# Feed-forward stage of a ViT block: token scales without the deviation, groups prepared one tile further ahead, centring on ScalarE, four first tiles and last adds on VectorE, two bank pairs for up

## The chip, the core and the metric

One Trainium2 chip, of which the kernel uses one core. Engines are TensorE (PE; PEld is its weight load), VectorE (DVE), ScalarE (ACT), GpSimd (POOL) and SyncE (SP, which issues the DMAs). The metric is device time in microseconds of one execution.

## What is computed

16 images of 3x256x256 go through a gradient filter (which leaves a map `h` of 16x256x256), a convolution over the tokens with a residual add, and a feed-forward block with a second residual add. Only the last is changed:

```
xn   = (h - mean) / sqrt(var + 1e-5)                    # per token, over 256 channels
act_quant(x): s = 127 / max(max|x|, 1e-5);  clip(round(x * s)) / s     # per token
gate = silu(act_quant(xn) @ Wg');  up = act_quant(xn) @ Wu'     # 256 -> 1024, W' ternary weights
h    = h + act_quant(gate * up) @ Wd'                    # 1024 -> 256
```

## The kernel before

Every engine has its own hand-written program; semaphores order them. Until about 199 us the kernel makes the map and the convolution; the change leaves that alone but for one small sum over the down weights. The feed-forward stage handles 32 tiles (n = 0..31) of 128 tokens by 256 channels, in 4 groups of 8 (`GT`); tile n is `(r, c)` with n = 8r + c.

The norm of a group, before its tiles can start: `stats` on DVE (L1407, one per tile); `deviations` on POOL (L647, 12 small instructions on 8 columns: the mean, at which `s_mean` is given, and then the inverse deviation `y`); `centre` on POOL (L645, h minus the mean, two tiles an instruction); `largest` on DVE (L1427, the largest magnitude of two centred tiles); `group_scales` on DVE (L1429, seven small instructions: `gsc` for gate, up and down, and `xsc`, the input scale). The first two tiles have their own copy of all that (`prepare_first`), the other six of group 0 follow. The steps of a group are put between the DVE instructions of earlier tiles by the tables `PIECES_0` (tiles of group 0) and `PIECES`: so many steps in each tile.

Each tile then goes through: `x_quantize` (ACT L842), a transpose on PE (L1033), `x_back` (ACT L850), `gate_up` (PE L1044: 4 matmuls for gate, 4 for up; gate alternates between two pairs of PSUM banks, up has one pair, freed by the product), `silu` (ACT L858, on two banks), the product (DVE L1481, 1024 elements), its largest magnitude (DVE L1485), and after every second tile a reciprocal (L1492) and the scale for both (L1495, which gives `s_psc`). Then `quantize` of both tiles (POOL L678), a DMA transpose of each on SP (L455), `down` five tiles later (PE L1055, L1057), `y_scale` from PSUM (ACT L867), `add_down` (POOL L691) and the store (SP L460). ACT runs in a step c: `y_scale(c-6)`, `silu(c-1)`, `x_back(c)`, `x_quantize(c+1)`. POOL runs in a step n: `add_down(n-6)`, then `deviations` and `centre` where it is their turn, then, for even n, `quantize` of n-2 and n-1 with the two `down_scales`.

Of the kernel before, what the change touches and what calls it, by code (L numbers as in the profile page):

```python
# [9 lines left out]
def build_vit_block(nc, x, scharr, gamma, beta, lam_re, lam_im, c_re, c_im, d_skip, w_gate, w_up, w_down, out):  # L10
# [31 lines left out]
    FIRST = 2  # L42
# [12 lines left out]
    PIECES = (4, 4, 0, 0, 2, 2, 3, 0)  # L55
    PIECES_0 = (6, 6, 4, 4, 0, 0, 7, 0)
# [11 lines left out]
    with ctx:  # L68
# [55 lines left out]
        ysb = mixed[:, INNER:INNER + 2 * H].rearrange("p (a n) -> p a n", a=2)  # L124
# [237 lines left out]
        def _(sp):  # L362
# [108 lines left out]
        def _(pool):  # L471
# [162 lines left out]
            def centre(r, i):  # L634

                first = r == 0 and i < FIRST
                if first:
                    pool.wait_ge(s_mom0, 4)
                elif i == 0 or (r == 0 and i == FIRST):
                    pool.wait_ge(s_mean, r + 1)  # L640
                n = GT * r + i
                if r >= 2:
                    pool.wait_ge(s_xq, n - 2 * GT + 2)
                mean = fmv[:, i:i + 2].rearrange("p (i w) -> p i w", w=1).broadcast_to((P, 2, H))
                pool.tensor_tensor(cen_slots(r, i, 2), h[:, n:n + 2, :], mean, op=ALU.subtract).then_inc(s_cen0 if first else s_cen, 1)  # L645

            def deviations(r):  # L647


                first = FIRST if r == 0 else 0  # L650
                cols = slice(first, GT)
                pool.wait_ge(s_fst, GT * (r + 1) - FIRST)
                if r >= 1:
                    pool.wait_ge(s_xsc0, 1)
                    pool.wait_ge(s_xsc, r)
                v, y, t = (fr[:, i, cols] for i in range(3))
                mean = fmv[:, cols]
                me, se, mo, so = (fst[:, cols, i] for i in (1, 2, 4, 5))
                tt(v, se, so, ALU.add)
                tt(t, me, mo, ALU.add)  # L660
                pool.tensor_scalar(mean, t, 0.5, None, op0=ALU.mult).then_inc(s_mean, 1)
                pool.wait_ge(s_mean, r + 1)
# [3 lines left out]
                tt(v, v, t, ALU.add)  # L666
# [4 lines left out]
                pool.tensor_tensor(y, y, t, op=ALU.mult).then_inc(s_dev, 1)  # L671
                pool.wait_ge(s_dev, r + 1)
# [16 lines left out]
            def add_down(n):  # L689
                pool.wait_ge(s_ysb, n + 1)  # L690
                pool.tensor_tensor(h[:, n, :], h[:, n, :], ysb[:, n % 2, :], op=ALU.add).then_inc(s_out, 1)  # L691

            centre(0, 0)
            deviations(0)
            for i in range(FIRST, GT, 2):
                centre(0, i)
            for n in range(NT + LAG + 1):
                if n > LAG:
                    add_down(n - LAG - 1)
                r, c = divmod(n, GT)  # L700
                if r < NT // GT - 1:
                    if c == (2 if r else 4):
# [843 lines left out]
```

## Time and profile before

| | us |
|---|---|
| median of 3 runs (347.69 to 350.11) | 349.0 |
| the profiled execution | 347.15 |
| its span, first to last instruction | 345.4 |
| feed-forward stage in the span | 199.3 to 345.4 |
| mean busy in the whole span: DVE, PE, POOL, ACT | 77%, 70%, 60%, 47% |
| mean granted TensorE clock | 0.877 of 2.4 GHz |

An engine executes its instructions in order; a wait of one instruction holds all behind it. Rows of the timeline give start and duration, and in brackets how long the engine had been idle and who released it. A start-to-start distance is what an instruction costs on its engine; the printed duration is longer where instructions overlap.

### The profile page before, as it was taken

Reading aid. Unit: us, or ns where it says so; the run is one execution under the profiler, and the core shown is the slowest. Engines: PE = TensorE matmul, PEld = TensorE weight load, DVE = VectorE, ACT = ScalarE, POOL = GpSimd, SP = SyncE. Lnnn points to the kernel's source line nnn. Section 1 sums busy time; section 2 is a strip of 40 time slices with the busy share of each in tenths; the row PEclk is TensorE's granted clock in tenths of the full one; section 3 lists DMA queues with packets and bytes.
Section 4 is the critical chain, followed back from the end, with each engine's and each line's share of the span. In section 5 each row is a group of like instructions: output and inputs, shape, how many; then the busy total and the mean of one; then the engine's idle time right before and its main releaser. Section 6 shows DMA issues by size and latency. Waiting matters only on the chain.

```text
span 345.4 us, 5561 instructions
## 1 busy us (share of the span) xinstructions
PE 241.3 (70%) x1840; PEld 136.3 (39%) x1840; DVE 264.7 (77%) x516; ACT 161.0 (47%) x260; POOL 205.9 (60%) x303
## 2 busy tenths in 40 slices
PE   0099795399953349927998617584796887899954
PEld 0044342144420017724877502242453454465632
DVE  3774999889779953993889494796895995998940
ACT  4415216268696442014550432462574574587721
POOL 3785312227344479951998017179389778967672
PEclk9999999699997559976999876699898999699995
DMA  5919707569908607947990300033344473466664
GB/s 176 275 26 332 218 15 264 181 169 222 223 0 200 226 2 162 218 81 164 217 199 5 61 0 2 0 62 62 63 91 92 93 156 73 93 134 126 149 137 137
DMA packets 80550, 44.07 MB, mean 128 GB/s; under 512 B 44937, under 2 KB 80137, under 8 KB 80523
## 3 DMA queue, kind: packets, MB, share of 16 engines
q1 hardware_dynamic: 80196, 43.74, 53.6%
q8 instruction: 12, 0.20, 0.3%
q14 instruction: 12, 0.10, 0.1%
q10 hardware_dynamic: 330, 0.03, 0.1%
HBM read 29.31 MB, written 4.49 MB: 98 GB/s over the span
## 4 chain that ended last, share of the span: by engine, by line
DVE 31%; POOL 25%; PE 16%; issue 14%; SPq 7%; ACT 4%; DMA 2%; POOLq 0%; ACTq 0%; DVEq 0%
POOL toe L678 10%; POOL h L691 6%; PE psum L987 4%; PE psum L907 4%; POOL fr L500 4%; POOL img L645 3%; DVE raw L1132 3%; SPq L380 3%; DVE st L1290 2%; PE psum L1001 2%; DVE gray_b L1273 2%; DVE img L1132 2%; DVE gray_b L1276 2%; DVE h L1281 2%; PE psum L997 2%
## 5 line engine op out<-in xcount | busy, mean ns | idle before, releaser
L907 PE MATMUL psum<-mixed,bparts 128*128 128x512 f16 x288 | 67.1, 394 | 20.2 <-POOL mixed L566 19.6
L678 POOL TENSOR_SCALAR toe<-toe,ptm 128x1024 f16<-128x1024 f32 x32 | 35.9, 1120 | 26.0 <-DVE ptm L1495 23.9
L907 PEld LDWEIGHTS psum<-mixed,bparts 128*128 128x128 f16 x288 | 28.4, 100 | 57.1 <-issue 23.0
L1481 DVE TENSOR_TENSOR toe<-psum,raw 128x1024 f32<-128x1024 f32 x32 | 39.1, 1221 | 8.6 <-PE psum L1044 4.3
L1044 PE MATMUL psum<-wuT,mixed 128*128 128x512 bf16 x128 | 36.4, 411 | 10.9 <-DVE toe L1481 10.8
L566 POOL TENSOR_TENSOR mixed<-gray_b,mixed 128x512 f16<-128x512 f32 x16 | 18.2, 1138 | 41.7 <-ACT mixed L749 41.6
L858 ACT ACTIVATE raw<-psum,gsc 128x1024 f32<-128x1024 f32 x32 | 35.6, 1112 | 12.2 <-PE psum L1044 12.2
L1485 DVE TENSOR_REDUCE ptm<-toe 128x1 f32<-128x1024 f32 x32 | 38.9, 1215 | 0.7
L1044 PE MATMUL psum<-wgT,mixed 128*128 128x512 bf16 x128 | 37.0, 416 | 2.9 <-ACT mixed L850 2.8
L1057 PE MATMUL psum<-wdT,toe 128*128 128x256 f16 x256 | 36.6, 291 | 0.0
L627 POOL TENSOR_TENSOR h<-h,bias 128x256 f32<-128x256 f32 x32 | 33.5, 1102 | 0.0
L867 ACT ACTIVATE mixed<-psum,ysc 128x256 f32<-128x256 f32 x32 | 15.1, 473 | 28.2 <-POOL h L691 18.5
L1057 PEld LDWEIGHTS psum<-wdT,toe 128*128 128x128 f16 x256 | 26.6, 104 | 4.2
L571 POOL TENSOR_TENSOR zlo<-z,zhi 128x512 f16<-128x512 f32 x15 | 17.3, 1156 | 17.8 <-ACT zhi L777 17.7
L987 PE MATMUL psum<-toe,zhi 128*32 128x128 f16 x448 | 26.8, 324 | 0.0
L1395 DVE SCALAR_TENSOR_TENSOR h<-psum,ksc,h 128x512 f32<-128x512 f32 x16 | 14.6, 920 | 15.1 <-PE psum L1001 14.2
L691 POOL TENSOR_TENSOR h<-h,mixed 128x256 f32<-128x256 f32 x32 | 22.7, 726 | 4.0 <-ACT mixed L867 4.0
L987 PEld LDWEIGHTS psum<-toe,zhi 128*32 128x32 f16 x448 | 23.6, 232 | 3.8 <-issue 3.8
L842 ACT ACTIVATE mixed<-img,xsc 128x256 f16<-128x256 f32 (+1 forms) x32 | 16.2, 506 | 19.2 <-DVE xsc L1444 19.2
L1044 PEld LDWEIGHTS psum<-wuT,mixed 128*128 128x128 bf16 x128 | 11.8, 103 | 32.0 <-DVE toe L1481 21.0
L645 POOL TENSOR_TENSOR img<-h,fmv 128x512 f32<-128x512 f32 x16 | 16.3, 1040 | 12.5 <-DVE fr L337 12.5
L987 PE MATMUL psum<-toe,zlo 128*32 128x128 f16 x224 | 22.2, 321 | 0.0
(215 smaller groups left out, 505.0 us busy)
## 6 DMA issues: line engine op xcount, KB each, us to landing
img<-in_x_dram SPq DMA_DIRECT2D x16, 768.0 KB, 6.3
toe<-filters SPq DMA_DIRECT2D x14, 512.0 KB, 6.1
out_dram<-h SPq DMA_DIRECT2D x32, 128.0 KB, 2.0
toe<-filters SPq DMA_DIRECT2D x14, 256.0 KB, 7.0
raw<-in_L_ffn_w_gate_dram SPq DMA_DIRECT2D x1, 1024.0 KB, 11.9
gray_b<-filters SPq DMA_DIRECT2D x2, 512.0 KB, 6.1
img<-in_L_ffn_w_up_dram SPq DMA_DIRECT2D x1, 1024.0 KB, 9.9
img<-in_L_ffn_w_down_dram SPq DMA_DIRECT2D x1, 1024.0 KB, 11.8
```

The source lines that it names most:

```text
L566: pool.tensor_tensor(gparts[:, u % PS, 1, :, 1:H + 1], gray[:, u % GS], gparts[:, u % PS, 0, :, 1:H + 1], op=ALU.subtract).then_inc(s_glo, 1)
L627: pool.tensor_tensor(h[:, t, ch], h[:, t, ch], bias[:, s:s + 1, ch].broadcast_to((P, B, CG)), op=ALU.add).then_inc(s_hb, 1)
L645: pool.tensor_tensor(cen_slots(r, i, 2), h[:, n:n + 2, :], mean, op=ALU.subtract).then_inc(s_cen0 if first else s_cen, 1)
L678: pool.tensor_scalar(pq[:, n % QR, :], prod[:, n % PR, :], ptm[:, 2, n % TR:n % TR + 1], HMAGIC, op0=ALU.mult, op1=ALU.add).then_inc(s_pq, 1)
L691: pool.tensor_tensor(h[:, n, :], h[:, n, :], ysb[:, n % 2, :], op=ALU.add).then_inc(s_out, 1)
L858: nc.scalar.activation(gate[:, c % 2].rearrange("p (j n) -> p j n", j=2), psum[:, 4 * (c % 2):4 * (c % 2) + 2, :], ACT.Silu, scale=gsc[:, ...
L907: last = T.matmul(dst, bparts[:, bp, 3 * o + dx, :], gparts[:, u % PS, gp, :, dx:dx + H], start=(dx + i == 0), stop=(dx + i == 4))
L987: last = T.matmul(psum[32 * j:32 * j + NT, 4 + g % 2, P * q:P * q + P], z[:, 0:NT, g * CG + c], blocks[:, c // CR, :, c % CR, e], start=(k ...
L1044: last = T.matmul(bank[b0 + j], xT[:, c % 2, k, :], w[:, k, IC // 2 * j:IC // 2 * (j + 1)], start=(k == 0), stop=(k == KC - 1))
L1057: last = T.matmul(bank[6][:, 0:H], pT[:, c % QR, o, :], wdT[:, o, :], start=False, stop=(o == IC - 1))
L1481: V.tensor_tensor(prod[:, n % PR].rearrange("p (j n) -> p j n", j=2), psum[:, 2:4, :], gate[:, n % 2].rearrange("p (j n) -> p j n", j=2), ...
L1485: V.tensor_reduce(ptm[:, 0, n % TR:n % TR + 1], prod[:, n % PR, :], axis=AX.X, op=ALU.max, apply_absolute_value=True).then_inc(s_am, 1)
```

## The change

- **Scales.** `xsc` no longer takes the inverse deviation: the quantized input is cen * 127 / max|cen|, in which the deviation cancels. DVE makes `xsc` from `fam` in three small instructions (`token_scales_of`); the three `gsc` products, which still need `y`, go to POOL as `group_scales`, at tile 3 for group 0 and at c == 7 of the group before for the others.
- **Centring** leaves POOL and becomes ACT Identity with bias `nmean`, one instruction a tile, at the places that the tables `CENTRE_0` and `CENTRE` give, behind `x_quantize`. `deviations` gets one instruction more (`nmean`) and makes the mean first; it starts at c == 1 instead of 2.
- **First tiles.** `FIRST` is 4 instead of 2; DVE centres these itself, gives `xsc` for two tiles, then for the next two, and only then makes the inverse deviation and `gsc`.
- **Order on DVE.** Stats of a group now come ahead of the largest magnitudes of the group before (tables `PIECES_0`, `PIECES_1`, `PIECES`, one for each group).
- **PSUM.** Gate has one pair of banks and up two. `ysb` has 4 buffers (`YR`) instead of 2. The sum over the down weights moves from ahead of the first tile to behind step 2.
- **End.** The last two tiles are scaled singly; the last one is quantized on DVE; the last four `down` go to four banks, and DVE scales and adds them straight from PSUM (`last_add`), without ACT and POOL.

```diff
-    FIRST = 2
+    FIRST = 4
+    LAST_BANKS = (6, 0, 1, 7)
+    YR = 4
-    PIECES = (4, 4, 0, 0, 2, 2, 3, 0)
-    PIECES_0 = (6, 6, 4, 4, 0, 0, 7, 0)
+    PIECES_0 = (4, 4, 3, 4, 0, 2, 3, 4)
+    PIECES_1 = (4, 0, 0, 1, 1, 3, 3, 3)
+    PIECES = (2, 0, 0, 1, 1, 3, 3, 3)
+    CENTRE_0 = {1: (4, 8), 4: (8, 12), 5: (12, 16)}
+    CENTRE = {2: (8, 11), 3: (11, 14), 4: (14, 16)}
...
+            def group_scales(r):
+                pool.wait_ge(s_xsc, r + 1)
+                tt(an, fam[:, cols], y, ALU.mult)
+                ts(an, an, CLIP, None, ALU.max)
+                pool.tensor_scalar(gsc[:, 0, tiles], an, wq[:, 0:1], None, op0=ALU.mult).then_inc(s_gsc, 1)
...
             def silu(r, c):
                 act.wait_ge(s_gate, n + 1)
+                elif c % GT == 0 or (c == FIRST and not from_start(r, c, FIRST + 1)):
+                    act.wait_ge(s_gsc, 3 * (r + c // GT) + 3)
...
+            def centre(r, first, stop):
+                act.wait_ge(s_mean, ready)
+                for i in range(first, stop):
+                    nc.scalar.activation(cen_slots(r + i // GT, i % GT, 1), h[:, bass.ds(GT * r + i, 1), :], ACT.Identity,
+                                         bias=nmean[:, i % GT:i % GT + 1]).then_inc(s_cen, 1)
...
             def stats(r, i):
+                if r >= 1:
+                    dve.wait_ge(s_dev, r)
                 V.bn_stats(fst[:, i, :], h[:, GT * r + i, :]).then_inc(s_fst, 1)
...
+            def token_scales_of(tiles, cols, s_xsc):
+                inverse = xr[:, cols]
+                link(V.tensor_scalar(inverse, fam[:, cols], CLIP * math.sqrt(EPS), None, ALU.max))
+                link(V.reciprocal(inverse, inverse))
+                V.tensor_scalar(xsc[:, tiles], inverse, QMAX, None, ALU.mult).then_inc(s_xsc, 1)
...
+            norms = chain(group_stats(0, FIRST, GT), group_stats(1, 0, 4), group_largest(0), group_stats(1, 4, GT), group_largest(1),
+                          group_stats(2, 0, GT), group_largest(2), group_stats(3, 0, GT), group_largest(3))
```

POOL in group 1, before: behind `deviations` of group 2 stand the quantizing of tiles 8 and 9, then the centring of group 2 (L645) between the adds, and only then the quantizing of tiles 10 and 11.

```order
L678 TENSOR_SCALAR toe<-toe,ptm 128x1024 [waits s_pT0,s_psc,s_dev]
L678 TENSOR_SCALAR toe<-toe,ptm 128x1024 [waits s_pT1,s_psc]
L685 TENSOR_TENSOR ptm<-ptm,gsc 128x2
L687 TENSOR_SCALAR ysc<-ptm,wq 128x2 [waits s_lim]
L691 TENSOR_TENSOR h<-h,mixed 128x256 [waits s_ysb]
L645 TENSOR_TENSOR img<-h,fmv 128x512 [waits s_xq,s_mean]
L645 TENSOR_TENSOR img<-h,fmv 128x512 [waits s_xq]
L691 TENSOR_TENSOR h<-h,mixed 128x256 [waits s_ysb]
L645 TENSOR_TENSOR img<-h,fmv 128x512 [waits s_xq] x2
```

POOL at the same place, now: there is no centring, and `deviations` of group 2 (from L511 on) follows the first add behind tiles 6 and 7 and gives `s_mean` at its third instruction (`nmean`, L658).

```order
L688 TENSOR_SCALAR toe<-toe,ptm 128x1024 [waits s_pT2,s_psc]
L688 TENSOR_SCALAR toe<-toe,ptm 128x1024 [waits s_pT3,s_psc]
L698 TENSOR_TENSOR ptm<-ptm,gsc 128x2 [waits s_am]
L700 TENSOR_SCALAR ysc<-ptm,wq 128x2 [waits s_lim]
L704 TENSOR_TENSOR h<-h,mixed 128x256 [waits s_ysb]
L511 TENSOR_TENSOR fr<-fst 128x8 [waits s_cen,s_gsc0,s_fst]
L508 TENSOR_SCALAR fmv<-fr 128x8 [waits s_p]
L658 TENSOR_SCALAR nmean<-fr 128x8 [waits s_p]
```

What moved: four long instructions leave POOL's queue, `deviations` stands one pair of tiles earlier, and the centring that follows its mean is ACT's.

ACT in group 1, from the end of step c = 2 to step 3 (L886 is `y_scale`, L877 `silu`, L865 `x_back`, L857 `x_quantize`, L900 the centring), now:

```order
L857 ACTIVATE mixed<-img,xsc 128x256 [waits s_xT]
L900 ACTIVATE img<-h,nmean 128x256 [waits s_xq,s_mean]
L900 ACTIVATE img<-h,nmean 128x256 x2
L886 ACTIVATE mixed<-psum,ysc 128x256 [waits s_out,s_ysc,s_y]
L877 ACTIVATE raw<-psum,gsc 128x1024 [waits s_prod,s_gate]
```

Before, `y_scale` (L867) stood right behind `x_quantize` (L842) there. Three centrings and their wait for `s_mean` have come between, ahead of the silu of the next tile.

The end of DVE, before (the last pair, tiles 30 and 31; `toe` holds the products):

```order
L1481 TENSOR_TENSOR toe<-psum,raw 128x1024 [waits s_up,s_silu,s_pq]
L1485 TENSOR_REDUCE ptm<-toe 128x1 [waits s_prod]
L1492 RECIPROCAL ptm<-ptm 128x2 [waits s_am]
L1495 SCALAR_TENSOR_TENSOR ptm<-ptm,gsc 128x2 [waits s_inv]
L68 UNCONDITIONAL_BRANCH
```

and now:

```order
L1554 TENSOR_TENSOR toe<-psum,raw 128x1024 [waits s_up,s_silu,s_pq]
L1557 TENSOR_REDUCE ptm<-toe 128x1 [waits s_prod]
L1559 RECIPROCAL ptm<-ptm 128x1 [waits s_am]
L1560 SCALAR_TENSOR_TENSOR ptm<-ptm,gsc 128x1 [waits s_c]
L1565 TENSOR_SCALAR toe<-toe,ptm 128x1024 [waits s_pT3,s_psc]
L1571 SCALAR_TENSOR_TENSOR h<-psum,ysc,h 128x256 [waits s_ysc,s_y] x4
```

DVE has taken over the quantizing of tile 31 and the last four adds, which stood on ACT (L867) and POOL (L678, L691).

## Rows read from the trace of the kernel before

**Rows 1.** Windows: length, busy us (count) of PE, PEld, DVE, ACT, POOL, clock, DMA.

```profile
307.00:329.00 22.00, 21.93 (x146) 13.30 (x145) 20.23 (x24) 16.64 (x30) 15.85 (x23) 1.00 0.64 138
```

**Rows 2.** Waits, 199 to 346 us: who waited for whom, total, times, longest.

```profile
DVE fam L1427 <- POOL img L645: 11.1, 4, 3.7
PE psum L1044 <- DVE toe L1481: 10.8, 9, 5.5
```

**Rows 3.** Timeline of DVE, products of six tiles: start, duration, instruction [idle before].

```profile
266.54 1.22 DVE L1481 TENSOR_TENSOR toe<-psum,raw 128x1024 f32<-128x1024 f32 x1
...
269.99 1.21 DVE L1481 TENSOR_TENSOR toe<-psum,raw 128x1024 f32<-128x1024 f32 x1
...
276.27 1.23 DVE L1481 TENSOR_TENSOR toe<-psum,raw 128x1024 f32<-128x1024 f32 x1
...
279.99 1.21 DVE L1481 TENSOR_TENSOR toe<-psum,raw 128x1024 f32<-128x1024 f32 x1
...
283.55 1.21 DVE L1481 TENSOR_TENSOR toe<-psum,raw 128x1024 f32<-128x1024 f32 x1
...
286.35 1.22 DVE L1481 TENSOR_TENSOR toe<-psum,raw 128x1024 f32<-128x1024 f32 x1
...
289.13 1.23 DVE L1481 TENSOR_TENSOR toe<-psum,raw 128x1024 f32<-128x1024 f32 x1 [0.31 <-ACT raw L858]
```

**Rows 4.** Timeline of DVE, start of the feed-forward stage.

```profile
199.32 0.75 DVE L1452 BATCH_NORM_STATS2 fst<-h 128x6 f32<-128x256 f32 x2
...
201.30 0.90 DVE L344 TENSOR_TENSOR fr<-fri 128x2 f32<-128x2 f32 x1
...
203.60 0.16 DVE L346 SCALAR_TENSOR_TENSOR fr<-fr 128x2 f32<-128x2 f32 x1
203.80 0.69 DVE L1427 TENSOR_REDUCE fam<-img 128x2 f32<-128x512 f32 x1
...
211.04 1.23 DVE L1481 TENSOR_TENSOR toe<-psum,raw 128x1024 f32<-128x1024 f32 x1 [3.27 <-PE psum L1044]
```

**Rows 5.** Timeline of POOL: first centring, one `deviations`, one pair late in the stage.

```profile
201.14 1.04 POOL L645 TENSOR_TENSOR img<-h,fmv 128x512 f32<-128x512 f32 x1 [12.46 <-DVE fr L337]
...
284.24 0.49 POOL L500 TENSOR_TENSOR fr<-fst 128x8 f32<-128x8 f32 x2
284.83 0.26 POOL L661 TENSOR_SCALAR fmv<-fr 128x8 f32<-128x8 f32 x1
...
289.19 2.35 POOL L678 TENSOR_SCALAR toe<-toe,ptm 128x1024 f16<-128x1024 f32 x2
...
326.95 2.33 POOL L678 TENSOR_SCALAR toe<-toe,ptm 128x1024 f16<-128x1024 f32 x2 [1.19 <-DVE ptm L1495]
...
330.00 1.41 POOL L691 TENSOR_TENSOR h<-h,mixed 128x256 f32<-128x256 f32 x2
```

**Rows 6.** Groups of ACT instructions by form: count, busy us, mean ns, idle before.

```profile
L858 ACT ACTIVATE raw<-psum,gsc 128x1024 f32<-128x1024 f32 x32 | 35.6, 1112 | 12.2 <-PE psum L1044 12.2
L842 ACT ACTIVATE mixed<-img,xsc 128x256 f16<-128x256 f32 x16 | 8.1, 506 | 18.3 <-DVE xsc L1444 18.3
```

**Rows 7.** DVE tensor_scalar from SBUF: duration ns min/median/max, starts, form.

```profile
L1321 DVE TENSOR_SCALAR z<-h,nr x2: 407/410/412, 121.2 to 121.5; 128x256 f32<-128x256 f32 x2
L1133 DVE TENSOR_SCALAR raw<-raw x1: 1227/1227/1227, 153.1 to 153.1; 128x2048 f32<-128x2048 f32 x1
```

**Rows 8.** Timeline of all engines, the end.

```profile
329.62 1.23 DVE L1481 TENSOR_TENSOR toe<-psum,raw 128x1024 f32<-128x1024 f32 x1 [0.34 <-ACT raw L858]
...
332.33 0.16 DVE L1495 SCALAR_TENSOR_TENSOR ptm<-ptm,gsc 128x2 f32<-128x2 f32 x1
...
339.99 1.91 PE L1057 MATMUL psum<-wdT,toe 128*128 128x256 f16 x8
...
342.49 0.72 POOL L691 TENSOR_TENSOR h<-h,mixed 128x256 f32<-128x256 f32 x1 [2.01 <-ACT mixed L867]
```

**Rows 9.** DMA issues: line, count, median us from issue to landing.

```profile
toe<-toe SPq DMA_TRANSPOSE x32, 3.1
```

More of the change, by code:

```diff
@@ L665, in deviations @@
                 tt(t, t, t, ALU.mult)
[L666 removed]
+                pool.tensor_tensor(v, v, t, op=ALU.add).then_inc(s_dev, 1)
+                pool.wait_ge(s_dev, r + 1)
                 tt(y, v, half_power[:, cols], ALU.pow)
@@ L709, in _ @@
                     down_scales(n - 2)
+            for n in range(NT - LAG, NT - LAST):
+                add_down(n)
         @block.scalar
@@ L877, in step @@
                     x_quantize(r, c + 1)
+                if centred is not None:
+                    centre(r, *centred)
             x_quantize(0, 0)
             for c in range(GT):
-                step(0, c)
-            with act.Fori(1, NT // GT - 1) as r:
+                step(0, c, True, CENTRE_0.get(c))
+                if c == 2:
+                    down_sums()
+            for r in range(1, NT // GT - 1):
                 for c in range(GT):
-                    step(r, c)
+                    step(r, c, True, CENTRE.get(c))
             for c in range(GT):
                 step(NT // GT - 1, c)
-            for c in range(LAG):
+            for c in range(LAG + 1 - LAST):
                 step(NT // GT, c, False)
-            y_scale(NT // GT, -1)
         @block.tensor
@@ L1452, in prepare_first @@
                     ins = V.bn_stats(fst[:, i, :], h[:, i, :])
-                ins.then_inc(s_fst0, 1)
-                yield from moments(0, cols, (s_fst0, 1), s_mom0)
-                yield from inverse_deviations(0, cols, s_std0)
-                largest(0, 0, s_cen0, 1, s_fam0)
-                yield
-                yield from group_scales(0, cols, (s_fam0, 1), s_fr0, s_xsc0)
-            def prepare(r):
-                first = FIRST if r == 0 else 0
-                cols = slice(first, GT)
-                done = GT * (r + 1) - FIRST
-                for i in range(first, GT):
+                link(ins)
@@ L1466, in prepare, with group_stats, group_largest @@
+            def group_stats(r, first, stop):
+                for i in range(first, stop):
                     stats(r, i)
                     yield
+            def group_largest(r):
+                first = FIRST if r == 0 else 0
+                done = GT * (r + 1) - FIRST
                 for i in range(first, GT, 2):
-                    largest(r, i, s_cen, (GT * r + i - FIRST) // 2 + 1, s_fam)
+                    largest(r, i)
                     yield
-                yield from group_scales(r, cols, (s_fam, done // 2), s_fr, s_xsc)
+                dve.wait_ge(s_fam, done // 2)
+                token_scales_of(slice(GT * r + first, GT * (r + 1)), slice(first, GT), s_xsc)
+                yield
@@ L1517, in _ @@
                     step(r, c, norms)
-            product(NT // GT, -1, iter(()))
+            last_product(NT - 2)
+            last_product(NT - 1)
+            last_quantize(NT - 1)
+            for n in range(NT - LAST, NT):
+                last_add(n)
 _INS = ['x', 'L0_tok_scharr', 'L0_attn_gamma', 'L0_attn_beta', 'L0_attn_LR', 'L0_attn_LI', 'L0_attn_CR', 'L0_attn_CI',
```

243 lines of the change are left out of this document (137 added, 106 removed).

## The prediction

> **What bounds the kernel now.** I read the busy times in windows first, then the waits, then the timelines of DVE, POOL and ACT through the feed-forward stage. In the last group, where no norms are left to make, PE is busy for 21.93 of 22.0 us at full clock [rows 1]: 146 matmuls, 19 a tile, so 7.7 tiles at 2.86 us. Ahead of that DVE sets the pace. An odd tile (with the pair's scale) takes 2.80 us there (283.55 to 286.35), an even one 2.47 (2.78 to 289.13, less 0.31 idle); four stats put into a tile add 0.92 and 1.09, so 0.25 each (276.27, 279.99, 283.55); a `largest` adds 0.49 (266.54 to 269.99 is 3.45, with two) [rows 3]. Product 0 starts at 211.04 [rows 4] and product 31, which I call T, at 329.62 [rows 8]: 118.6 us. Of these, 16 even and 15 odd tiles explain 81.5; 24 stats, 15 `largest` and four chains of seven small scale steps of about 1.3 make 18.4; so 18.7 us are waits. The largest of them is 11.1 us for POOL's centring, in four places of up to 3.7 [rows 2]. Behind T come another 15.8 us to the end of the span at 345.4. So three things can be won: the waits between groups, some work on DVE, and the tail.
>
> **The start.** DVE's small linked steps are 0.20 apart (203.60 to 203.80) and a `largest` is 0.69 [rows 4]; a centring of one tile on DVE is 0.41, two overlapped 0.73 [rows 7]. From 199.32: four stats 1.43 (two take 0.75), mean 0.6, two centrings 0.73, `largest` 0.72, three steps 0.6, which gives the first `xsc` at 203.4. The second pair takes 2.05 more; the rest of the variance and the inverse deviation are twelve steps (2.4), and `gsc` 0.8, so 208.6. Silu takes 1.11 [rows 6]: product 0 could start at 209.8. The other path to it, from `xsc` through the up matmuls, took about 5.2 before (203.80 to 211.04, less 2.0 for reduction and scales [rows 4]) and would end at 208.7, so it is hidden. Gain 1.2.
>
> **The work on DVE from product 0 to T.** Tiles 81.5, as before. Norms: 24 stats 6.0, 14 `largest` 6.9, four chains of three steps 2.4: 15.3 against 18.4.
>
> **The waits on DVE, now.** Small POOL steps are 0.29 apart (284.24 to 284.83 is two), two quantizings with their scales 3.05 (326.95 to 330.00), an add 0.70 [rows 5].
> - In product 0 the stats of group 1 wait for `s_dev`. POOL starts at the eighth stat, 209.9, and needs eight steps: 212.2. DVE would be there at 210.9: **1.3**. With four stats, product 1 starts at 214.6, and with two `largest` and the chain its pair's scale is given at 218.9.
> - Product 4. POOL quantizes tiles 0 and 1 until 222.0, makes `gsc` of group 0 in five steps (223.5) and the mean of group 1 by 224.35. ACT stands at the centring of tiles 8 to 11; I take 0.5 each, from the 506 ns of the quantizing of the same shape [rows 6]. So 226.35, and with a silu 227.45. DVE has done tiles 2 and 3 at 225.2: **2.2**.
> - Products 10 and 18. Behind a pair's scale POOL needs 3.05 for its quantizing, 0.7 for an add and 0.9 for the mean, 4.7 in all. Then ACT, which waits there with `y_scale` and silu queued behind, needs three centrings 1.5, `y_scale` 0.5, silu 1.1: 7.8 behind the scale. DVE makes two tiles meanwhile (5.27). So 2.5, and 0.3 for the next tile behind the next centrings: 2.8 in each of two groups, **5.6**.
> - Product 24 needs `gsc` of group 3: POOL's quantizing 3.05, an add 0.7, five steps 1.5, then silu 1.1, against two tiles: **1.1**.
> - Products 25 to 31 go by PE: 7 x 2.86 is 20.0 against 18.3: **1.7**.
>
> Together 11.9 against 18.7.
>
> **Contention.** At 201.30 a DVE step on two columns took 0.90 instead of 0.16 and ended, at 202.20, with the POOL instruction that had begun at 201.14 (1.04) [rows 4, 5]. POOL will be busier (below). Lower bound nothing. Upper bound: each of 16 pair scales and of 8 steps in the chains waits for half a quantizing, 0.56: 13.4. I take 1.0, since POOL still waits for most pair scales, 1.19 us in the pair shown [rows 5], and is idle when DVE makes one.
> The Trainium skill (SBUF — State Buffer, "SBUF: two separate sides") says that DVE and GpSimd share one pair of ports as an exclusive lock: whoever begins first holds it for the whole instruction, against DVE instructions with two SBUF inputs or in a two-port mode. By that rule every such step that meets a POOL instruction waits to its end, which is the upper bound and speaks against this change; the row at 201.30 agrees, and how often they meet no row of before can tell.
>
> **T** is then 209.8 + 81.5 + 15.3 + 11.9 + 1.0 = 319.5, 10.1 earlier.
>
> **The tail.** A product to its scale takes 2.87 (329.62 to 332.49) [rows 8]; quantizing on DVE about 0.65, half of the 2048 elements of 1.23 [rows 7]; the transpose 3.1 [rows 9]; the last `down` 2.1, as slow as at 339.99 (1.91 and the first matmul) [rows 8], or half of that if PE is still at full clock; the add from PSUM I put at 0.45, between 0.3 (a quarter of a product [rows 8]) and POOL's 0.7; then 2.2 from the last add (343.2) to the end of the span. That is T + 11.5 against T + 15.8: gain 4.3. POOL's own last scales need the magnitude of tile 31 (T + 2.5) and one add, so they are done by T + 4.5, behind the transpose.
>
> **Costed at nothing.** *Two pairs for up*: PE waited 10.8 us for the product [rows 2], but DVE was the bound there; if PE were, it would be a gain of a few of these. *One pair for gate*: matmuls 0.9 and silu 1.1 [rows 6] with two hand-overs are under 2.5, below the 2.86 of a tile; without that room it would cost 0.3 a tile. *Four `ysb`*: `y_scale` no longer stands before a silu for want of an add; I count none of it. *The down weights' sum*: 1 us of PE and 0.4 of ACT behind step 2, while DVE is busy to 218.9; uncovered, 1.4. *ACT unrolled*: no row prices it; a few more instruction loads, between nothing and 1 us.
>
> **Sum.** Start 1.2, DVE work 3.1, waits 6.8, contention -1.0, tail 4.3: 14.4 us, span 345.4 to 331.0. The profiled execution is 347.15, 1.75 above its span, and the median of the runs another 1.85 above that. So 349.0 - 14.4 = 334.6; I say 334.5. A measurement tells about 1% (3.5 us) from no change.
>
> **Rivals.**
> - *More gain.* If ACT's centring never holds a silu (POOL ahead), 7.8 of the waits go, and the contention: 325.7. For it: ACT had idle time, 18.3 us for `xsc` alone [rows 6]. Against: the mean is behind POOL's whole pair in program order.
> - *The waits stay.* POOL's work for a group is now 4 x 4.46 (326.95 to 331.41), `deviations` 4.95 (284.24 to 289.19) and 0.3, and `group_scales` 1.5: 24.6 us [rows 5]. DVE's is 4 x 5.27 + 2.0 + 2.0 + 0.6 = 25.7. Each delay of POOL passes on. If the waits stay at 18.7, the time is 334.5 + 6.8 - 1.0 = 340.3; anything from 338 to 345 is this case.
> - *No change by the port.* The upper bound of 13.4 instead of 1.0: 346.9. This is the lock of the Trainium skill named above, taken at its full price. Against: most pair scales find POOL idle.
> - *Slower.* ACT is in order, so what waits for `s_mean` there holds `y_scale`, silu, `x_back` and through them PE and DVE. If the mean of a group came a pair later than I have it, each of the three groups would lose another 5.3: 350.4. From 6.0 a group on it is over 352.5. It would need POOL to start `deviations` only behind another quantizing, against its program order; a late stat could do it, but DVE makes the eighth one with the pair's scale.
> - *Not done as said.* If `xsc` was not on the path, its chain brings nothing; that is within the first two terms (4.3), so 338.8.
>
> **How the numbers follow.** Forecast (330 to 338) 0.65; more gain 0.08; waits stay 0.17; no change 0.06; slower 0.04. The range 329 to 342 leaves out most of the first rival, the upper end of the second, and the last two, some 0.2. Faster by over 1% (below 345.5) 0.90, within 1% 0.06, slower 0.04.
>
> **What would show it.** Product 0 at 209.8 (209 to 211) and the pair scales of tiles 0, 1 near 219. DVE's waits for ACT (silu) at products 4, 10 and 18 of about 2 us each, with ACT idle before a centring until POOL's `nmean`; no wait of DVE for POOL's centring. T near 319.5. The last add 9.3 behind T. Wrong would be: DVE steps of 0.16 to 0.2 that take up to 1.1 in many pairs (the port); ACT idle before centring for over 5 us (the slower rival); product 4 at 225.2 without a wait (more gain).

## The result, and the profile after

| | before | after |
|---|---|---|
| median, first comparison | 348.35 us | 331.94 us (326.76 to 334.14) |
| ratio, with its 95% interval | | 0.9431 (0.9313 to 0.9549) |
| median, second comparison | 349.76 us | 331.16 us (330.17 to 334.49) |
| ratio, with its 95% interval | | 0.9514 (0.9454 to 0.9573) |
| first stat of the feed-forward stage, two profiles each | 199.32, 201.82 | 201.71, 197.58 |
| end of the span | 345.4, 347.9 | 332.3, 328.5 |
| **the stage, first stat to end** | **146.08, 146.08** | **130.59, 130.92** |

The forecast was 334.5 against 349.0, a ratio of 0.9585, with a range from 329 to 342. The change is faster, as predicted, and by more: the first ratio times 348.35 is 328.5, just below the range. Such a ratio leaves disturbed executions out, which left two of the first four (326.76 and 330.77); the medians of those four give 0.9529. The second ratio times the same 348.35 is 331.4, inside the range: on which side of 329 one comparison falls is chance.

The last three rows of the table are the main reading. Spans are printed to 0.1 us, so the stages are good to about that. In the two profiles of each kernel the stage agrees to 0.4 us. It gained 15.3 us, where the prediction had 14.4. What varies is its start, behind 200 us of program that the change leaves alone but for the small sum over the down weights.

The page of after, in its costliest groups (busy time, mean ns, idle time in front and what ended most of it):

```profile
L688 POOL TENSOR_SCALAR toe<-toe,ptm 128x1024 f16<-128x1024 f32 x31 | 34.7, 1120 | 20.9 <-DVE ptm L1542 18.7
L877 ACT ACTIVATE raw<-psum,gsc 128x1024 f32<-128x1024 f32 x32 | 35.6, 1111 | 19.7 <-POOL gsc L681 8.9
L1526 DVE TENSOR_TENSOR toe<-psum,raw 128x1024 f32<-128x1024 f32 x30 | 36.5, 1218 | 9.4 <-ACT raw L877 7.4
L1084 PE MATMUL psum<-wgT,mixed 128*128 128x512 bf16 x128 | 36.4, 411 | 10.0 <-ACT mixed L865 9.9
```

DVE's 11.1 us for POOL's centring and PE's 10.8 us for the product [rows 2] are gone. In their place DVE waits 7.4 us for silu, and silu 8.9 us for POOL's `gsc`. DVE's main waits, from the timeline of after (start, duration, and in brackets the idle time ahead and its releaser):

```profile
201.71 1.41 DVE L1479 BATCH_NORM_STATS2 fst<-h 128x6 f32<-128x256 f32 x4
...
211.95 1.23 DVE L1526 TENSOR_TENSOR toe<-psum,raw 128x1024 f32<-128x1024 f32 x1
214.25 0.43 DVE L1457 BATCH_NORM_STATS2 fst<-h 128x6 f32<-128x256 f32 x1 [1.07 <-POOL fr L663]
...
229.52 1.23 DVE L1526 TENSOR_TENSOR toe<-psum,raw 128x1024 f32<-128x1024 f32 x1 [2.27 <-ACT raw L877]
...
252.04 1.23 DVE L1526 TENSOR_TENSOR toe<-psum,raw 128x1024 f32<-128x1024 f32 x1 [2.01 <-ACT raw L877]
...
273.52 1.23 DVE L1526 TENSOR_TENSOR toe<-psum,raw 128x1024 f32<-128x1024 f32 x1 [0.31 <-ACT raw L877]
...
277.49 1.23 DVE L1526 TENSOR_TENSOR toe<-psum,raw 128x1024 f32<-128x1024 f32 x1 [1.48 <-PE psum L1084]
...
280.92 1.23 DVE L1526 TENSOR_TENSOR toe<-psum,raw 128x1024 f32<-128x1024 f32 x1 [0.56 <-ACT raw L877]
...
301.62 1.23 DVE L1526 TENSOR_TENSOR toe<-psum,raw 128x1024 f32<-128x1024 f32 x1 [1.27 <-ACT raw L877]
...
321.06 1.23 DVE L1554 TENSOR_TENSOR toe<-psum,raw 128x1024 f32<-128x1024 f32 x1
...
323.77 0.43 DVE L1560 SCALAR_TENSOR_TENSOR ptm<-ptm,gsc 128x1 f32<-128x1 f32 x1
324.24 0.75 DVE L1565 TENSOR_SCALAR toe<-toe,ptm 128x1024 f16<-128x1024 f32 x1
...
329.71 0.48 DVE L1571 SCALAR_TENSOR_TENSOR h<-psum,ysc,h 128x256 f32<-128x256 f32 x1 [1.45 <-PE psum L1103]
```

These are the first stat, product 0, the wait for `s_dev`, products 4, 10, 16, 17, 18, 24 and 31 (T), and the end. ACT shows who was late ahead of products 4, 10 and 16; L900 is the centring, L877 the silu:

```profile
226.73 1.70 ACT L900 ACTIVATE img<-h,nmean 128x256 f32<-128x256 f32 x4 [3.68 <-POOL nmean L658]
...
249.29 1.30 ACT L900 ACTIVATE img<-h,nmean 128x256 f32<-128x256 f32 x3 [1.90 <-POOL nmean L658]
...
272.32 1.11 ACT L877 ACTIVATE raw<-psum,gsc 128x1024 f32<-128x1024 f32 x1 [3.60 <-POOL gsc L681]
```

### The profile page after: what moved, and what is told of

It is laid out like the page before. It is cut to its first block, busy times and chain, and to the rows that moved or that the text cites. A ratio compares the mean times of both kernels' runs of the same rounds, so it can differ in the third digit from the quotient of the medians.

```text
span 332.3 us, 5548 instructions
## 1 busy us (share of the span) xinstructions
PE 239.3 (72%) x1840; PEld 136.4 (41%) x1840; DVE 267.3 (80%) x515; ACT 168.3 (51%) x284; POOL 195.1 (59%) x306
## 4 chain that ended last, share of the span: by engine, by line
DVE 37%; PE 18%; POOL 16%; issue 13%; SPq 8%; ACT 4%; DMA 3%; ACTq 0%; POOLq 0%; DVEq 0%
POOL toe L688 6%; PE psum L1024 5%; PE psum L944 4%; DVE raw L1180 3%; POOL fr L511 3%; SPq L385 3%; POOL h L704 3%; DVE ptm L1530 3%; DVE st L1338 2%; PE psum L1038 2%; DVE gray_b L1321 2%; DVE img L1180 2%; DVE toe L1526 2%; PE psum L1034 2%; DVE gray_b L1324 2%
## 5 line engine op out<-in xcount | busy, mean ns | idle before, releaser
L944 PE MATMUL psum<-mixed,bparts 128*128 128x512 f16 x288 | 70.0, 405 | 20.3 <-POOL mixed L577 19.7
L688 POOL TENSOR_SCALAR toe<-toe,ptm 128x1024 f16<-128x1024 f32 x31 | 34.7, 1120 | 20.9 <-DVE ptm L1542 18.7
L877 ACT ACTIVATE raw<-psum,gsc 128x1024 f32<-128x1024 f32 x32 | 35.6, 1111 | 19.7 <-POOL gsc L681 8.9
L1526 DVE TENSOR_TENSOR toe<-psum,raw 128x1024 f32<-128x1024 f32 x30 | 36.5, 1218 | 9.4 <-ACT raw L877 7.4
L638 POOL TENSOR_TENSOR h<-h,bias 128x256 f32<-128x256 f32 x32 | 40.2, 1708 | 0.0
L1530 DVE TENSOR_REDUCE ptm<-toe 128x1 f32<-128x1024 f32 x30 | 36.3, 1211 | 0.5
L1103 PE MATMUL psum<-wdT,toe 128*128 128x256 f16 x256 | 33.2, 273 | 0.0
L582 POOL TENSOR_TENSOR zlo<-z,zhi 128x512 f16<-128x512 f32 x15 | 17.3, 1156 | 17.8 <-ACT zhi L795 17.7
L833 ACT ACTIVATE mixed<-psum 128x512 f32<-128x512 f32 x16 | 9.2, 593 | 28.1 <-PE psum L1024 28.1
L777 ACT ACTIVATE toe<-psum 128x1024 f32<-128x1024 f32 x16 | 16.2, 1012 | 12.6 <-PE psum L944 12.5
L1006 PE MATMUL psum<-zhi,state_w 128*128 128x512 f16 x16 | 7.1, 445 | 20.9 <-DVE img L1385 16.8
L632 POOL TENSOR_TENSOR mixed<-z 128x512 f32<-128x512 f32 x5 | 16.2, 3231 | 8.6 <-PE psum L1038 8.6
L1084 PEld LDWEIGHTS psum<-wgT,mixed 128*128 128x128 bf16 x128 | 12.0, 102 | 22.2 <-ACT mixed L865 13.0
```

The costliest lines, as they stand in the source:

```text
L582: pool.tensor_tensor(zlo[:, tokens_of(u), :], z32[:, u % UG], zhi[:, tokens_of(u), :], op=ALU.subtract).then_inc(s_zlo, 1)
L638: pool.tensor_tensor(h[:, t, ch], h[:, t, ch], bias[:, s:s + 1, ch].broadcast_to((P, B, CG)), op=ALU.add).then_inc(s_hb, 1)
L688: pool.tensor_scalar(pq[:, n % QR, :], prod[:, n % PR, :], ptm[:, 2, n % TR:n % TR + 1], HMAGIC, op0=ALU.mult, op1=ALU.add).then_inc(s_pq, 1)
L877: nc.scalar.activation(gate[:, c % 2].rearrange("p (j n) -> p j n", j=2), psum[:, 0:2, :], ACT.Silu, scale=gsc[:, 0, bass.ds(n, 1)]).then_ ...
L944: last = T.matmul(dst, bparts[:, bp, 3 * o + dx, :], gparts[:, u % PS, gp, :, dx:dx + H], start=(dx + i == 0), stop=(dx + i == 4))
L1084: last = T.matmul(bank[b0 + j], xT[:, c % 2, k, :], w[:, k, IC // 2 * j:IC // 2 * (j + 1)], start=(k == 0), stop=(k == KC - 1))
```

## The experiments

A stage is always counted from the first stat (`BATCH_NORM_STATS2` at about 200 us) to the end of the span. 130.75 stands for after, the mean of its two profiles. Every other kernel here has one profile, and how far a stage can move without an edit shows at the last experiment (1.4 us). A gain below that is told by its waits alone.

**The same kernels again.**

> The changed kernel once more, unaltered. Its four times so far go from 326.8 to 334.1 us, those of the kernel before only from 347.7 to 350.1. Theory 1: the spread lies ahead of the feed-forward stage (201.7 us to its first stat in the profiled run of after, 199.3 before), where the change touches nothing; from the first stat to the end it is 130.6 us within 1 in every profile, and a profiled run of 327 to 331 us then begins the stage at about 195 to 199. Theory 2: the feed-forward stage itself varies, so a run of 327 to 331 has a stage of 125 to 128 that begins at 201 to 202.

> The kernel before once more, unaltered, because the whole sum rests on one execution of it. Theory 1: its feed-forward stage is 146.1 us within 0.5 again, as that of the changed kernel was 130.6 and 130.9, and only the start of the stage (199.3) moves, by up to 4 us. Rival: the stage before varies by 2 us or more, and the gain of 15.3 us between the two profiled stages is partly chance.

Measured: stages of 130.92 and 146.08, beginning at 197.58 and 201.82. Theory 1 holds for both: the stage agrees, its start does not. The gain of 15.3 us is no chance of one profile. Over all comparisons the 71 times of before go from 343.5 to 354.2 (mean 348.6, standard deviation 2.3), the ten of after from 326.8 to 334.5 (mean 331.6, 2.4). The means differ by 17.0, with a standard error of 0.8. Whether the 1.7 beyond the stage is chance or an earlier start is not settled. If a run's start is estimated as its time less 1.8 (from span to time) and less its kernel's profiled stage, then kernels with that part unaltered begin 2.4 us ahead of before in one comparison (18 runs against 11) and 0.2 ahead in another (18 against 34). So no steady earlier start shows.

**The mean earlier, the scales earlier, both.** POOL's order, in the loop over n (`variance` is what is left of `deviations` behind `s_mean`):

```diff
                 if r == 0 and c == 3:
+                    deviations(1)          # now only the mean
                     group_scales(0)
                 if r < NT // GT - 1:
+                    if r and c == 0:
+                        deviations(r + 1)  # ahead of the pair's quantize
                     if c == (1 if r else 4):
-                        deviations(r + 1)
+                        variance(r + 1)
-                    if c == 7:             # these two lines: gsc_early
+                    if c == 6:
                         group_scales(r + 1)
```

> POOL makes the mean of a group (three small instructions) ahead of the pair's quantizing instead of behind it, in group 1 ahead of the scales of group 0; nothing else is altered. Theory 1 (ACT's centring waits for a mean that stands behind a pair in POOL's order, and the silu behind it holds DVE): ACT's idle time before its centring falls from 3.7 and 1.9 us to under 1, the waits at products 4 and 10 from 2.27 and 2.01 to about 0.9 and 0, the feed-forward stage from 130.6 to 126 to 128. Rival (POOL is the bound by its work, so 0.9 us ahead of a quantizing is passed on): the waits move to later products and the stage stays within 1 of 130.6.

> POOL makes the scales of the next group one step earlier, at the tile c == 6, ahead of the quantizing of the fifth pair, where it waits for DVE anyhow, instead of behind it. Theory 1: silu waits 2.3, 3.6 and 3.0 us for these scales at the heads of groups 1, 2 and 3, which costs DVE 1.5 to 2.3 around product 17 and 1.27 at product 24; without these waits the stage falls from 130.6 to 127.5 to 128.5. Rival: the silu then waits as long for its gate matmuls, and the stage stays within 1 of 130.6.

> The two edits together, the mean ahead of the pair's quantizing and the scales of the next group a step earlier. If both waits are on the path and independent, the gains add up: the stage falls from 130.6 to 124 to 126, and DVE's idle time before its products from 9.4 us to under 4. If POOL's work is the bound, or the two waits hide each other, it gains no more than the better of the two alone.

Stages: 130.53, 129.18 and 129.75. `gsc_early` gave 1.6, between its theory and its rival. The gain came at product 24, which no longer waited; at products 16 to 19 the wait only moved, to 18 (2.29, for silu) and 19 (0.80). `mean_early` gave 0.2, as its rival said, and both together 1.0, no more than the better one alone. `mean_early` did shorten the waits it was meant for (product 4: 1.04 instead of 2.27; product 10: none), but product 13 then waited 2.95, for up matmuls. The chain behind that, in `mean_early`, first on POOL, then PE, ACT and DVE (POOL L695 quantizes, PE L1112 begins a `down`, PE L1095 is gate or up, ACT L897 is `y_scale`, DVE L1553 a pair's scale):

```profile
249.87 1.67 POOL L511 TENSOR_TENSOR fr<-fr,half_power 128x8 f32<-128x8 f32 x1
...
253.59 2.35 POOL L695 TENSOR_SCALAR toe<-toe,ptm 128x1024 f16<-128x1024 f32 x2
```

```profile
251.81 0.27 PE L1112 MATMUL psum<-wd_sum,one 128*128 128x256 f16 x1
...
253.66 1.03 PE L1095 MATMUL psum<-wuT,mixed 128*128 128x512 bf16 x4
...
257.82 0.40 PE L1112 MATMUL psum<-wd_sum,one 128*128 128x256 f16 x1 [3.02 <-DMA toe<-toe]
258.01 1.92 PE L1114 MATMUL psum<-wdT,toe 128*128 128x256 f16 x8
259.71 1.91 PE L1095 MATMUL psum<-wgT,mixed 128*128 128x512 bf16 x4
261.42 1.91 PE L1095 MATMUL psum<-wuT,mixed 128*128 128x512 bf16 x4
```

```profile
259.96 0.47 ACT L897 ACTIVATE mixed<-psum,ysc 128x256 f32<-128x256 f32 x1 [4.30 <-PE psum L1114]
261.67 1.11 ACT L888 ACTIVATE raw<-psum,gsc 128x1024 f32<-128x1024 f32 x1 [1.23 <-PE psum L1095]
```

```profile
255.42 0.52 DVE L1553 SCALAR_TENSOR_TENSOR ptm<-ptm,gsc 128x2 f32<-128x2 f32 x1
...
263.47 1.22 DVE L1537 TENSOR_TENSOR toe<-psum,raw 128x1024 f32<-128x1024 f32 x1 [2.95 <-PE psum L1095]
```

DVE, no longer held, gave the scale of tiles 8 and 9 by 248.83, when product 10 began, but POOL stood in the variance and an add, and quantized them only at 253.59. So the transposes were late, PE waited 3.02 at a `down`, and came out of that at half clock (four up matmuls 1.91 instead of 1.03). `y_scale` waited for the `down`, the silu for gate matmuls, and product 13 for the up matmuls behind them.

The clock is most of that wait. From the start of the `down` to the end of up PE took 5.5 us (257.82 to 263.33); the same instructions one tile earlier, at full clock, had taken 2.9 (251.81 to 254.69). With 2.9 the up matmuls would have ended at 260.7, by this estimate 0.2 after DVE came to product 13 (263.47 less 2.95). In after the quantizing of these tiles began no earlier (254.35), but PE stayed at full clock there (1.00 from 257 to 264), and product 13 did not wait.

**POOL's block in pieces.** The five steps up to `s_dev` at c = 1, the power at 3, the last four at 5; with both early edits.

```diff
-                    if c == (1 if r else 4):
-                        variance(r + 1)
+                    if c in ((1, 3, 5) if r else (4, 5, 6)):
+                        variance(r + 1, c // 2 if r else c - 4)
```

> Both early edits together (mean ahead of the pair's quantizing, scales of the next group at c == 6), and POOL's remaining ten steps for the inverse deviation in three pieces at c = 1, 3 and 5 (in group 0 at tiles 4, 5 and 6) instead of one block of 4.3 us ahead of the quantizing of tiles 8 and 9, or 16 and 17. Theory 1 (with both early edits product 13 still waits 2.97 and product 21 1.99 us, since that block makes POOL late with its quantizing, and with it the transposes, the down matmuls and y_scale, which stands ahead of a silu on ACT): in pieces of 1.4, 1.7 and 1.2 us no quantizing is late by more than 2, both waits go, stage 124.5 to 126.5 after 129.75. Rival (POOL's whole work in a group is what bounds, so it does not matter where the block stands): stage within 1 of 129.75.

Stage 125.65: theory 1. The quantizing of tiles 8 and 9 now begins at 250.81, PE idles 0.18 at most from 250 to 266, and product 13 does not wait. The stage in one row:

```profile
201.95:327.60 125.65, 100.67 (x616) 57.97 (x616) 111.22 (x195) 80.45 (x153) 83.43 (x163) 0.95 0.47 101
```

The columns are the window, its length, busy us of PE, PEld, DVE, ACT and POOL with counts, the mean granted clock, DMA share and GB/s; after has a clock of 0.93 (0.95 in `after_again`) and 111.73 on DVE, before 0.86 and 110.93. POOL's work is what it was in after (83.38); only its order changed.

**Centring back on POOL, and DVE's order with it.** Pairs of tiles by POOL at the places of before; then, in a second kernel, `largest` later on DVE as well.

```diff
-    PIECES_0 = (4, 4, 3, 4, 0, 2, 3, 4)    # the tables: second kernel only
-    PIECES_1 = (4, 0, 0, 1, 1, 3, 3, 3)
-    PIECES = (2, 0, 0, 1, 1, 3, 3, 3)
+    PIECES_0 = (4, 4, 3, 4, 0, 0, 5, 4)
+    PIECES_1 = (4, 0, 0, 0, 2, 3, 3, 3)
+    PIECES = (2, 0, 0, 0, 2, 3, 3, 3)
...
+                pool.tensor_tensor(cen_slots(r, i, 2), h[:, n:n + 2, :], mean, op=ALU.subtract).then_inc(s_cen, 2)
...
+                    for i in ({3: (0, 2), 4: (4, 6)} if r else {5: (0, 2, 4, 6)}).get(c, ()):
+                        pool_centre(r + 1, i)
...
-                step(0, c, True, CENTRE_0.get(c))
+                step(0, c, True, None)         # no centring on ACT; the other groups alike
```

> The changed kernel with one part undone: the centring of tiles 4 to 31 is POOL's again, two tiles an instruction, at the places of the kernel before, and ACT has none. Theory 1 (the move to ACT is worth its 1.04 us an instruction on POOL, the engine that passes its delays on): POOL gets about 4.2 us more work in a group whose work was put at 24.6 against DVE's 25.7, so three groups lose 3 to 5 us each; stage 139 to 146, and the 7.4 us that products wait for silu fall while waits for POOL's centring come back. Rival (ACT's centring only trades a wait for POOL for one for ACT): the stage stays at 129 to 133.

> Centring on POOL as in the run before, and DVE's search for the largest magnitudes later: in group 0 in the products 5 and 6 instead of 4 and 5, in the others from product 3 of the group on instead of 2. With POOL's centring the stage was 148.45 instead of 130.8, and the whole loss stood in three places of 6.7 to 8.1 us where DVE came to a largest magnitude before its tiles were centred. Theory 1 (POOL's longer work is the cause, 4.2 us more a group): the wait only moves, stage 142 to 148. Rival (the order on DVE, made for ACT's centring, is the cause): the waits fall to under 3 us each, stage 132 to 137.

Stages: 148.45 and 139.36. DVE in the first, then in the second:

```profile
238.04 0.69 DVE L1477 TENSOR_REDUCE fam<-img 128x2 f32<-128x512 f32 x1 [6.67 <-POOL img L713]
...
266.25 0.69 DVE L1477 TENSOR_REDUCE fam<-img 128x2 f32<-128x512 f32 x1 [8.00 <-POOL img L713]
...
300.32 0.69 DVE L1477 TENSOR_REDUCE fam<-img 128x2 f32<-128x512 f32 x1 [7.75 <-POOL img L713]
```

```profile
232.80 0.69 DVE L1477 TENSOR_REDUCE fam<-img 128x2 f32<-128x512 f32 x1 [4.26 <-POOL img L713]
...
260.46 0.69 DVE L1477 TENSOR_REDUCE fam<-img 128x2 f32<-128x512 f32 x1 [5.20 <-POOL img L713]
...
291.75 0.69 DVE L1477 TENSOR_REDUCE fam<-img 128x2 f32<-128x512 f32 x1 [4.97 <-POOL img L713]
```

Undoing this one part costs 17.7 us, more than the whole change gained and more than the expectation allowed (stage 139 to 146), so the parts do not add up: DVE's new order is made for ACT's centring. Of the 17.7, 9.1 come back when DVE comes later, so that much is the order. The other 8.6, 2.9 a group, stays, and DVE still waits 4 to 5 us for POOL in each of three places. The second stage lies between the two ranges of its expectation. Whether the 8.6 is POOL's work or an order still too early is not shown: a still later `largest` was not tried.

**The PSUM banks as before.** Gate on pairs 0 and 2 in turn, up on pair 1 alone.

```diff
-                for w, b0, freed, done, slots in ((wgT, 0, s_silu, s_gate, 1), (wuT, 2 + 2 * (c % 2), s_prod, s_up, 2)):
+                for w, b0, freed, done, slots in ((wgT, 4 * (c % 2), s_silu, s_gate, 2), (wuT, 2, s_prod, s_up, 1)):
...
```

> The changed kernel with the PSUM banks as before: two pairs for gate, one for up. The prediction put this swap at nothing, since DVE sets the pace. Theory 1: the stage is 130.8 within 1. Rival: with one pair the up matmuls of the next tile wait for the product again (10.8 us of idle time on PE before), which after the change lies on the path in the last eight tiles and where a silu has been late: 2 to 5 us more, stage 133 to 136.

Stage 130.72, time 333.59: the swap is worth nothing here, as theory 1 said. PE's waits for the product came back (7.6 us in ten places) and cost nothing.

**The old end.** The last pair scaled together and quantized by POOL, the last four tiles through `y_scale` and `add_down`.

```diff
-            for n in range(NT - LAG, NT - LAST):
+            for n in range(NT - LAG, NT):
                 add_down(n)
...
-            last_product(NT - 2)
-            last_product(NT - 1)
-            last_quantize(NT - 1)
-            for n in range(NT - LAST, NT):
-                last_add(n)
+            product(NT // GT - 1, GT - 1, norms)
```

> The changed kernel with the old end: the last pair scaled and quantized together by POOL, the last four tiles through ACT's scale and POOL's add, one bank. Theory 1 (each step of the tail was as counted): last product to end 15.8 us instead of 11.2, stage 135.2. Rival (part of the gain is PE's clock at the end, 0.98 instead of 0.71 there, and not the shorter chain): the tail comes back at 13 to 14.5, stage 132.5 to 134.

Stage 135.48, 4.7 more. From T (321.97) to the end 15.5 instead of 11.24: theory 1's number. It does not tell the shorter chain from the clock, since the old end brought the low clock back with it: 0.70 from T on, with an idle time of 2.60 on PE ahead of the last two `down`.

**The weights' scaling on ACT.** In the stage ahead, DVE scaled each of the three weights in two passes.

```diff
+                nc.scalar.activation(raw[i], raw[i], ACT.Copy, bias=MAGIC, scale=winv[:, i:i + 1]).then_inc(s_wscl, 1)
...
-                link(V.tensor_scalar(raw[i], raw[i], winv[:, c], -1.0, ALU.mult, ALU.max))
-                V.tensor_scalar(raw[i], raw[i], 1.0, MAGIC, ALU.min, ALU.add).then_inc(s_clip, 1)
...
+                V.tensor_scalar(raw[i], raw[i], MAGIC - 1.0, MAGIC + 1.0, ALU.max, ALU.min).then_inc(s_clip, 1)
```

> The changed kernel with one edit in the stage that the change leaves alone: the scaling and rounding of the three weights (2048 elements a partition) is ACT's, and DVE does one clipping instead of two passes. In all nine profiles so far the time from POOL's last zlo to DVE's last add_conv, ahead of the feed-forward stage, goes from 72.35 to 77.1 us; the first of the two DVE passes takes 1.8 to 10.9 us for the same tile shape while POOL works beside it. Theory 1 (the two engines' meeting there makes the spread of the measured times): without that pass the stretch is 68 to 72 us, the feed-forward stage is 130.8 as ever but begins at 193 to 197.5, and the times lie within 3 us of each other, near 327. Rival (the stretch goes by PE and the clock it is granted, and DVE has room): 72 to 77 as before, stage begins at 198 to 203, time near 331.

The stretch was 71.2 us, as theory 1 said and less than in any kernel with that pass, and the stage 130.81. But the stage began at 198.49, and the six times go from 327.8 to 331.8, median 330.46, only 0.7 to 1.5 below after's two medians: start and time lie in the rival's ranges. So the pass has a part in the stretch, and a smaller one in the time than theory 1 gave it.

**Both together.**

> The two edits that gained, together: POOL's steps in pieces with the mean and the scales early (stage 125.65 instead of 130.8), and the weights' scaling on ACT (stretch of 71.2 us ahead of the stage instead of 72.4 to 77.1). They touch different stages, so if the decomposition holds the gains add up: stage 125.7 within 0.5, beginning at 194 to 199, times 321 to 326.5. If the start of the stage goes by something else than that DVE pass, the stage still is 125.7 but begins at 199 to 202, and the time is 326.5 to 330.

Median 321.15 (320.59 to 324.66), ratio to before 0.929 (0.9207 to 0.9372). The stage was 124.21 and began at 195.39, so it beats both kernels. It is 6.9 below `spread`'s median of 328.03: 1.4 in the stage, the rest ahead of it. The stage was expected within 0.5 of 125.7, and the 1.4 are no work of an edit, since POOL's order in the stage is `spread`'s. Most of them (1.2) is the clock at one place, ahead of product 9; `spread` first, then `best`:

```profile
242.68 0.28 PE L1116 MATMUL psum<-wd_sum,one 128*128 128x256 f16 x1 [2.08 <-DMA toe<-toe]
...
244.26 1.91 PE L1099 MATMUL psum<-wgT,mixed 128*128 128x512 bf16 x4
```

```profile
236.33 0.28 PE L1124 MATMUL psum<-wd_sum,one 128*128 128x256 f16 x1 [2.13 <-DMA toe<-toe]
...
237.32 1.03 PE L1107 MATMUL psum<-wgT,mixed 128*128 128x512 bf16 x4
```

PE idled as long in both, but only in `spread` did it go on at half clock, and product 9 waited 1.29 there and nothing in `best`. Ahead of the stage the clock was higher, too: 0.94 in `best` over the stretch of the weights, 0.87 in `ternary_act`. So how much of the rest the weights' scaling gave is not settled.

## Why the prediction was right and wrong

**The stage was right, by its terms.** Product 0, T and the sum are counted from the first stat; the other rows are waits or stretches:

| term | predicted | after |
|---|---|---|
| product 0 | 10.5 | 10.24 |
| wait for `s_dev` | 1.3 | 1.07 |
| product 4 | 2.2 | 2.27 |
| products 10, 11 | 2.8 | 2.01 + 0.28 |
| products 16 to 19 | 2.8 (at 18, 19) | 0.31 + 1.48 + 0.56 + 0.28 |
| product 24 | 1.1 | 1.27 |
| products 24 to 31 | 20.0 | 19.44 |
| contention up to T | 1.0 | about 1.25 |
| T | 120.2 | 119.35, 119.64 |
| T to the end | 11.5 | 11.24, 11.28 |
| sum | 131.7 | 130.59, 130.92 |

The small differences: two centrings on DVE took 0.61, not 0.73; and the contention came from six small DVE steps of 0.41 to 0.43 instead of 0.16 to 0.17, 0.25 each, the sixth behind T.

Two terms came out by luck. *The tail.* Its terms add up to 11.4, not 11.5. The scale and the quantizing on DVE took 0.4 more than counted, the transpose up to the last `down` 3.5 instead of 3.1. The last `down` made good for both: 1.2 to its end instead of 2.1. It ran at full clock (0.98 from 320 on, where before had 0.71 from 329 on), which the prediction had left open between 2.1 and half of it:

```profile
328.51 0.28 PE L1101 MATMUL psum<-wd_sum,one 128*128 128x256 f16 x1 [0.78 <-DMA toe<-toe]
328.63 1.04 PE L1103 MATMUL psum<-wdT,toe 128*128 128x256 f16 x8
```

*The waits before.* Not all of the 18.7 that were left over are waits: the timeline of before prints 16.3 between product 0 and T, and about 1.9 are five small DVE steps of 0.34 to 0.75 that took longer than their 0.16 to 0.22. So contention was in the kernel before already, and did not come on top. In after the printed waits are 10.7, and waits and contention together fell by about what the sum had.

Of what the prediction costed at nothing, only the swap of banks has a run of its own. The four `ysb`, the moved sum and ACT's unrolling have none, nor have the new scales and the four first tiles.

**One wait stood elsewhere.** The prediction priced `gsc` only at product 24. In after, silu 16 waited 3.60 for `gsc` of group 2, and PE stood idle meanwhile. What followed differs between the two profiles. In after the gate and up matmuls of tile 17 then ran at half clock, and products 17 and 18 lost 1.48 and 0.56; in `after_again` they ran at full clock, and only 18 lost, 1.81, to the late mean as predicted. After first, then `after_again`:

```profile
273.76 1.88 PE L1084 MATMUL psum<-wgT,mixed 128*128 128x512 bf16 x4 [1.40 <-ACT mixed L865]
```

```profile
269.87 1.04 PE L1084 MATMUL psum<-wgT,mixed 128*128 128x512 bf16 x4 [1.38 <-ACT mixed L865]
```

The sum over products 16 to 19 was nearly the same (2.63 and 2.40), as if the two delays overlapped. The prediction has no term for the half clock.

**The step that failed is the one from the stage to the time.** "So 349.0 - 14.4" carries everything ahead of the first stat over from before as a constant, with no term of its own, and the range was put together from the unknown costs of the stage alone, around a median of three runs that lay within 2.4 us. That part is no constant: the start of the stage went from 197.6 to 204.7 in the profiles that have it unaltered, and the kernel before from 343.5 to 354.2. Two measured groups of four to ten runs can differ by 2 to 3 us for that alone, as the two ratios of the same kernel do (0.9431 and 0.9514). Of the 6.0 us between the forecast and 328.5, about 1 is the stage, as its two profiles have it; the rest is ahead of it, or in the stages of runs without a profile. Why the start moves stays open. A further 3 us on the low side of the range would have been in order. That the first comparison fell just outside was chance: the ten runs of after have a mean of 331.6.

**The rivals.** "More gain" named the right reserve for the wrong place: `mean_early` took most of ACT's waits before the centring away (3.68 to 2.43, 1.90 to none) and gained nothing, and only when the block that this uncovered was cut up did 5.1 us come back. "The waits stay" had the mechanism, POOL passing its delays on, but DVE was held for 10.7 us, not 18.7; with the centring on POOL the times are in that case or above it (340.96 and 349.77). "No change by the port" did not occur: six steps met a POOL instruction, 0.25 us each. Nor did the slower one: ACT's longest idle time before a centring was 3.68, not over 5. "Not done as said" was not tested.

## What to carry to other kernels

A wait that is removed can uncover the next one: before moving a step forward, list what its engine still has to do behind it, and cut long blocks of small steps into pieces that fit between the urgent ones. Where PE then idles, look at its clock behind the idle time before blaming the queue. An order table and the engine that feeds it are one change; one of them undone alone can cost more than both gained. And take the spread of the part that isn't touched into the range, from as many runs as there are, or forecast the stage alone.

## What the runs showed of the hardware

*A small DVE step held to the end of a POOL instruction.* In `mean_early` the step at 255.42 took 0.52 and ended at 255.94, when POOL's quantizing from 253.59 (2.35) ended, too. By the Trainium skill (SBUF — State Buffer, "SBUF: two separate sides") the one that begins first holds the shared ports for its whole instruction; this trace agrees. The six steps of after, too, end where a POOL instruction ends, and cost about 1.5 us of the stage together. Not every step is held: a reciprocal between two of them (at 262.80, 0.20) ended inside POOL's add.

*The same pass, 1.8 to 10.9 us.* The first pass over a weight (L1180 in both kernels below), while POOL works beside it; after, then `after_again`:

```profile
143.35 10.94 DVE L1180 TENSOR_SCALAR raw<-raw,winv 128x2048 f32<-128x2048 f32 x1
...
170.66 1.80 DVE L1180 TENSOR_SCALAR img<-img,winv 128x2048 f32<-128x2048 f32 x1
...
185.97 6.18 DVE L1180 TENSOR_SCALAR img<-img,winv 128x2048 f32<-128x2048 f32 x1
```

```profile
142.98 8.03 DVE L1180 TENSOR_SCALAR raw<-raw,winv 128x2048 f32<-128x2048 f32 x1
...
168.11 1.93 DVE L1180 TENSOR_SCALAR img<-img,winv 128x2048 f32<-128x2048 f32 x1
...
184.09 2.91 DVE L1180 TENSOR_SCALAR img<-img,winv 128x2048 f32<-128x2048 f32 x1
```

The three passes together differ by 6 us between two executions of one kernel, and the stretch that holds them (from POOL's last `zlo` to DVE's last `add_conv`) by 3.4. POOL's adds in the convolution took 1708 ns in the mean in the one and 1123 in the other. Which of the two engines holds the other is not settled, nor how far this makes the spread. Against it: `pool_centre` has the longest stretch of all (77.1) with passes of only 13.1 us in sum, at a clock of 0.84 over the stretch, where `after_again` had 12.9, 72.35 and 0.87. And without the pass, the six times of `ternary_act` still span 3.9 us, those of `after_again` 4.3.

*An idle PE can cost twice, and not each time.* In `mean_early` PE ran at a granted clock of 0.52, about the 1.2 GHz level, from 257 to 264, behind an idle 3.02 us, and at 1.00 (2.4 GHz) from 245 to 254. The tail of after, with idle times of 0.8 to 1.0, kept 0.98. In between it went either way. Behind idle times of 2.08 and 2.13 at the same place the clock was 0.83 (238 to 248) in `spread` and 1.00 (231 to 241) in `best`. Behind 1.16 and 1.40 it was 0.69 (272 to 277.5) in after, and behind 1.20 and 1.38 it was 1.00 (267.9 to 273.4) in `after_again`. So two executions of the same instructions can differ by a wait of 1.3 to 1.5 us. What decides it, no run here shows.
